# Queries and transposed maxima of four attention stages added by VectorE, not through TensorE

## The chip, the cores and the metric

The kernel runs on the 8 cores of one Trainium2 chip. Each core works on one sequence of 512 tokens by 128 features with its own copy of the weights, and no core waits for another. The time is the device time of the slowest core, in microseconds, as the median of several runs. Five engines work side by side on a core, each on its own queue in order: TensorE (PE, with its weight loads as PEld), VectorE (DVE), ScalarE (ACT), GpSimd (POOL) and SyncE (SP), which only issues transfers here.

## What is computed

One block of a transformer in fp32: causal attention with 16 heads of 8 features, then a mixture of 8 experts (top 2 by a gate) with 512 hidden features.

```python
y = _layernorm(_layernorm(x), ln_w, ln_b)
q, k, v = (einsum('bsd,hde->bhse', y, w) for w in (wq, wk, wv))
scores = q @ k.T / sqrt(8) + causal
attn = softmax(scores) @ v
x = x + attn @ wo + _layernorm(x)          # attention and its residual
z = _layernorm(x)
mask = softmax(gate(z) where it is in the top 2)
x = x + z + mean over e of (relu(z @ W1[e] + b1[e]) @ W2[e] + b2[e]) * mask[e]
```

## The kernel before

**Stages.** Attention runs in 8 stages: two halves of the queries (256 each) by four groups of 4 heads (`STAGES`, stages 0 to 3 are the first half, 4 to 7 the second). The queries of a group lie in `q1`, 32 rows to a head, its keys in `kz`, zero outside the rows of a head, so that one product of 128 rows gives one head. A stage `s` goes through these steps:

- MX (PE line 1689): scores with queries as rows, one head and one tile of 128 queries at a time, into the scores banks 0 to 2 of `shared` (from stage 4 on, three banks in turn). DVE reads each bank (line 1475), adds the causal mask and puts the negated row maximum into `qn`. In stages 4 to 7 that is a tile of 384 and one of 512 columns per head.
- NMT (PE lines 1699 and 1701): once the stage's last maximum is read, a product with the identity copies the 256 queries from `q1` into a work bank, and two products of 128 columns transpose `qn` and add it there. The maxima stand in a row of their own, where the keys have a one, so that scores from this sum come out with the maximum taken off.
- Q2 (ACT line 1324): the work bank is copied to `q2`.
- ST (PE line 1715): scores with keys as rows, from `kz` and `q2`, into two banks `st_ps` in turn. EX (ACT line 1332) writes their exponentials to `p`, and gives the bank free for the ST after the next. PM (POOL line 1239) cuts `p` on the diagonal.
- PV (PE line 1732), when PM has done all 4 heads, then OC (ACT line 1339), NT (PE line 1616, DVE lines 1490 and 1492): values, copied out, transposed, divided.

Work banks (3 and 4 of `shared` from stage 4 on) go round over all other products: NMT, NT, the spreading of keys and queries (KS and QS, PE lines 1670 and 1673, copied out by ACT in lines 1313 and 1317), and the projections. A step takes its bank when the reader of the step before in that bank is done.

**Beside attention.** The weights of the experts come in 16 pieces (W 0 to 15) through four buffers `w_raw`: SP issues the load of a piece when POOL is done with the piece four places before it (line 1178 or 1180). ACT or DVE rounds the piece to `w_hi` (lines 1344 and 1483), POOL subtracts (`w_lo`, line 1245). Between these loads SP issues 24 copies of keys into `kz` (line 1170), four for each KS, once ACT has copied that KS out. XR (POOL lines 1224 to 1231) builds the residual. Then the experts: L1 and L2 (PE lines 1783 to 1804), three products each for a chunk of 256 or 512 tokens, their relu on ACT or DVE, the remainders on POOL.

**Order.** No scheduler decides at run time. `tensor_plan`, `scalar_plan`, `vector_plan` and `pool_plan` give each step a position by rule, and the tables `TENSOR_MOVED`, `SCALAR_MOVED`, `VECTOR_MOVED` and `POOL_MOVED` put most steps at a position of their own. Each engine runs its steps sorted by position. An instruction that waits holds up everything behind it on its engine.

## Time and profile before

| | us |
|---|---|
| runs: median of 3 (lowest to highest) | 112.25 (111.72 to 112.29) |
| profiled execution | 112.44 |
| its span on the slowest core (core 0) | 110.7 |
| spans of the other cores | 109.0 to 110.6 |
| granted TensorE clock, mean of a core | 0.997 to 1.000 |

Of the 112.44 us, 110.7 lie between the first and the last instruction of the slowest core and 1.7 around them. In this trace attention proper runs from about 15 to 61 us, the experts from there to 108. The profile shows the time a matmul takes from its start to its end; neighbouring matmuls overlap, so that its share of the span counts some time twice over. "idle before" stands in brackets behind an instruction, with the one that ended it.

### The profile page before, as it was taken

What the parts mean: (1) busy time and instruction counts of PE and PEld (TensorE: products, weight loads), DVE (VectorE), ACT (ScalarE), POOL (GpSimd) and SP (SyncE); (2) the same over time, 40 slices, a digit from 0 to 9 for tenths busy, and PEclk for the clock granted to TensorE, in tenths of its full rate; (3) what the DMA queues carried; (4) which work ended last, traced back from release to release, by engine and by line L of the source; (5) the groups of instructions that cost most, each with busy time, mean ns of one, the idle gap of its engine ahead of it and who ended that gap; (6) DMA issues with size and microseconds to landing.
All of it is one profiled execution on the core that took longest, in us unless ns stands there. A gap on an engine that the chain in (4) does not pass through costs nothing.

```text
span 110.7 us, 2787 instructions; the slowest of 8 cores (109.0 to 110.7 us)
## 1 busy us (share of the span) xinstructions
PE 105.3 (95%) x852; PEld 92.2 (83%) x852; DVE 91.8 (83%) x302; ACT 78.0 (70%) x187; POOL 89.9 (81%) x117
## 2 busy tenths in 40 slices
...
DMA packets 9053, 8.07 MB, mean 73 GB/s; under 512 B 1304, under 2 KB 7504, under 8 KB 9040
## 3 DMA queue, kind: packets, MB, share of 16 engines
...
q10 hardware_dynamic: 720, 0.33, 1.4%
q8 instruction: 7, 0.11, 0.5%
q14 instruction: 6, 0.05, 0.2%
HBM read 6.84 MB, written 0.28 MB: 64 GB/s over the span
## 4 chain that ended last, share of the span: by engine, by line
PE 70%; DMA 12%; POOL 7%; SPq 3%; issue 2%; DVE 2%; ACT 2%; DVEq 0%; POOLq 0%
PE st_ps L1627 7%; PE st_ps L1715 6%; DMA junk<-masks 6%; PE pv_ps L1732 5%; PE shared L1783 5%; DMA w_raw<-in_w_dram 5%; PE shared L1689 5%; PE shared L1785 4%; PE shared L1784 4%; PE pv_ps L1804 3%; PE st_ps L1804 3%; PE pv_ps L1802 3%; PE pv_ps L1801 3%; PE st_ps L1801 3%; PE st_ps L1802 3%
## 5 line engine op out<-in xcount | busy, mean ns | idle before, releaser
L1475 DVE CUSTOM_DVE_ANT_0 junk<-shared,mask 128x384 f32<-128x384 f32 (+2 forms) x64 | 28.2, 486 | 3.7 <-PE shared L1689 2.5
L1332 ACT ACTIVATE p<-st_ps 128x384 f32<-128x384 f32 (+1 forms) x48 | 24.1, 528 | 5.0 <-PE st_ps L1715 4.6
L1245 POOL TENSOR_TENSOR w_lo<-w_raw,w_hi 128x512 fp32r<-128x512 f32 x16 | 21.0, 1319 | 2.3 <-ACT w_hi L1344 1.5
L1239 POOL TENSOR_SCALAR_AFFINE_SELECT p<-p 128x256 f32<-128x256 f32 x32 | 13.3, 433 | 6.5 <-ACT p L1332 6.5
L1689 PE MATMUL shared<-kz,q 128*128 128x512 f32 (+3 forms) x49 | 18.1, 402 | 0.1
L1715 PE MATMUL st_ps<-q,kz 128*128 128x256 f32 x96 | 18.1, 281 | 0.0
L1715 PEld LDWEIGHTS st_ps<-q,kz 128*128 128x128 f32 x96 | 15.4, 189 | 2.7 <-ACT p L1332 1.1
L1132 POOL TENSOR_TENSOR kz<-p,kz 128x256 fp32r<-128x256 f32 (+1 forms) x15 | 14.1, 961 | 1.0 <-ACT p L1377 1.0
L1783 PE MATMUL shared<-x,w_lo 128*128 128x256 f32 (+1 forms) x44 | 13.7, 312 | 0.0
L1132 POOL TENSOR_TENSOR kz<-early,kz 128x256 fp32r<-128x256 f32 x15 | 12.1, 819 | 1.4 <-DVE early L1568 1.2
L1784 PE MATMUL shared<-x,w_hi 128*128 128x256 f32 (+1 forms) x44 | 13.0, 295 | 0.0
L1785 PE MATMUL shared<-x,w_hi 128*128 128x256 f32 (+1 forms) x44 | 13.0, 295 | 0.0
L1132 POOL TENSOR_TENSOR kq<-p,q 128x256 fp32r<-128x256 f32 (+1 forms) x12 | 11.5, 972 | 0.6 <-ACT p L1377 0.6
L1732 PE MATMUL pv_ps<-p,v_op 128*32 128x256 f32 (+1 forms) x192 | 10.7, 349 | 0.3 <-POOL p L1239 0.3
L1373 ACT ACTIVATE kz<-shared,b_t 128x256 fp32r<-128x256 f32 (+1 forms) x17 | 8.5, 502 | 3.1 <-PE shared L1785 1.9
L1627 PE MATMUL st_ps<-ident 128*128 128x128 f32 x46 | 8.6, 354 | 1.6 <-POOL ident L1197 1.6
L1689 PEld LDWEIGHTS shared<-kz,q 128*128 128x128 f32 x49 | 8.7, 188 | 1.7 <-DVE qn L1475 0.9
L1627 PEld LDWEIGHTS st_ps<-ident 128*128 128x128 f32 x46 | 8.1, 267 | 1.6 <-POOL ident L1197 1.6
L1377 ACT ACTIVATE p<-shared,b_t 128x256 f32<-128x256 f32 (+1 forms) x17 | 9.0, 529 | 0.0
L1783 PEld LDWEIGHTS shared<-x,w_lo 128*128 128x128 f32 x44 | 8.3, 188 | 0.8 <-DVE early L1568 0.2
L1564 DVE TENSOR_SCALAR kz<-shared,b_t 128x256 fp32r<-128x256 f32 (+1 forms) x15 | 7.4, 495 | 1.5 <-PE shared L1785 1.4
L1784 PEld LDWEIGHTS shared<-x,w_hi 128*128 128x128 f32 x44 | 8.3, 190 | 0.3
...
## 6 DMA issues: line engine op xcount, KB each, us to landing
...
```

What stands on the lines that cost most here:

```text
L1132: engine.tensor_tensor(h_lo[n % RING][:, 0:tokens], hr[n % RING][:, 0:tokens], h_hi[n % RING][:, 0:tokens].bitcast(F32), ALU.subtract).the ...
L1239: g.affine_select(out=v, in_=v, compare_op=ALU.is_ge, fill=0.0, base=0, pattern=[[0, 2], [1, P]], channel_multiplier=-1).then_inc(p_masked, 1)
L1245: g.tensor_tensor(w_lo[:, n, part], w_raw[:, step[1] % WRAW, :], w_hi[:, n, part].bitcast(F32), ALU.subtract).then_inc(w_lo_ready, 1)
L1332: a.activation(p[:, s % 2, h, 4 * u:4 * u + w // P, :].rearrange("p b q -> p (b q)"), st_ps[:, n % 2, 0:w], ACT.Exp, scale=scale).then_inc ...
L1475: last = v.tensor_tensor_reduce(out=junk[:, n % 2, part], in0=bank_of(step)[:, part], in1=mask[:, S - w:S], op0=ALU.add, op1=ALU.min, scal ...
L1627: t.matmul(st_ps[:, 1, 0:P], ident[:, :], ident[:, :], start=True, stop=True)
L1689: last = t.matmul(bank_of(step)[:, at:at + len(heads) * w].rearrange("p (h k) -> p h k", k=w), q1[:, g, i * P:(i + 1) * P], kz[:, g, heads ...
L1715: last = t.matmul(st_ps[:, n % 2, at:at + tiles * P], kz[:, g, h, j * P:(j + 1) * P], q2[:, s % 2, first:first + tiles * P], start=True, s ...
L1732: last = t.matmul(pv_ps[R * h:R * h + R, s % 2, first:first + tiles * P], v_op[:, j, HG * g + h, :], p[:, s % 2, h, 4 * u + at // P:4 * u ...
L1783: t.matmul(bank, w1_of(w_lo, e, c), x2_hi[:, cols], start=True, stop=False)
L1784: t.matmul(bank, w1_of(w_hi, e, c), x2_lo[:, cols], start=False, stop=False)
L1785: t.matmul(bank, w1_of(w_hi, e, c), x2_hi[:, cols], start=False, stop=True).then_inc(l1_filled, 1)
```

## The change

In stages 4 to 7 (`ADDED`) NMT only transposes `qn`, and the step Q2 moves from ACT to DVE: it reads the work bank, adds the queries of `q1` and writes `q2`. Stages 0 to 3 stay as they were. A semaphore of its own (`q2_added`) tells PE that these sums are ready, and that the work bank is free.

```diff
+ADDED = [4, 5, 6, 7]
 # scalar_plan
-    ... [(HG * s - 2 + 0.65, ("Q2", s)) for s in range(1, len(STAGES))]
+    ... [(HG * s - 2 + 0.65, ("Q2", s)) for s in range(1, len(STAGES)) if s not in ADDED]
 # vector_plan
-    rules += [(HG * (s + 2) + 1 + 0.6, ("NT", s)) for s in range(LAST - 1)]
+    rules += [(HG * (s + 2) + 1 + 0.6, ("NT", s)) for s in range(LAST - 1)] + [(HG * s - 2 + 0.65, ("Q2", s)) for s in ADDED]
 # work_read
-                "NMT": (q2_ready, n + 1),
+                "NMT": q2_done(n),
+        def q2_done(s):
+            if s in ADDED:
+                return q2_added, ADDED.index(s) + 1
+            return q2_ready, sum(n not in ADDED for n in range(s + 1))
 # VectorE
+                elif k == "Q2":
+                    s = step[1]
+                    half, g = STAGES[s]
+                    work_full(dve, ("NMT", s))
+                    dve.wait_ge(st_filled, ST_AT[s - 1, 0, 0])
+                    v.tensor_tensor(q2[:, s % 2, :], bank_of(("NMT", s))[:, 0:HALF],
+                                    q1[:, g, half * HALF:half * HALF + HALF].bitcast(F32), ALU.add).then_inc(q2_added, 1)
 # TensorE, NMT
-                    t.matmul(bank[:, 0:HALF], ident_r[:, :], q1[:, g, half * HALF:half * HALF + HALF], start=True, stop=False)
+                    alone = s in ADDED
+                    if not alone:
+                        t.matmul(bank[:, 0:HALF], ident_r[:, :], q1[:, g, half * HALF:half * HALF + HALF], start=True, stop=False)
                     for i in range(2):
                         last = t.matmul(bank[:, i * P:(i + 1) * P], qn[:, s % 2, i, :, :].rearrange("p h r -> p (h r)"), ident_r[:, :],
-                                        start=False, stop=(i == 1))
+                                        start=alone, stop=alone or i == 1)
 # TensorE, ST
-                        pe.wait_ge(q2_ready, s + 1)
+                        pe.wait_ge(*q2_done(s))
 # TENSOR_MOVED, two of some 400 lines that the four tables change
-    ('MX', 0, 1, 0): -0.9098,
+    ('MX', 0, 1, 0): -0.8958,
```

All four tables are written anew, so that steps move on every engine, from the first stage to the experts. On PE, among others: QS of group 1 goes ahead of MX of stage 0, head 1 (the table line above); QS of group 2, second half, and the last ST of stage 3 go from ahead of the first MX of stage 5 to behind NMT 4; NMT 5 goes one step forward, NMT 6 two steps back; PV 5 starts one ST earlier, the last ST of stage 7 one L1 earlier.

POOL from PM of stage 3 to PM of stage 5; AFFINE_SELECT is PM, the three rows that write `rs`, `early` and `xr` are XR 1. Before:

```order
L1245 TENSOR_TENSOR w_lo<-w_raw,w_hi 128x512
L1239 AFFINE_SELECT p<-p 128x2x128 x3
L1224 TENSOR_TENSOR rs<-rs_in,half_neg 128x2
L1227 TENSOR_SCALAR early<-early,mv,rs 128x128 x2
L1231 TENSOR_TENSOR xr<-early 128x256
L1239 AFFINE_SELECT p<-p 128x2x128
L1245 TENSOR_TENSOR w_lo<-w_raw,w_hi 128x512 x2
```

XR 1 stands behind the third PM of stage 4 there, and W 5 and W 6 behind the fourth. And now, from W 4 on:

```order
L1254 TENSOR_TENSOR w_lo<-w_raw,w_hi 128x512
L1248 AFFINE_SELECT p<-p 128x2x128
L1233 TENSOR_TENSOR rs<-rs_in,half_neg 128x2
L1236 TENSOR_SCALAR early<-early,mv,rs 128x128 x2
L1240 TENSOR_TENSOR xr<-early 128x256
L1248 AFFINE_SELECT p<-p 128x2x128 x2
L1254 TENSOR_TENSOR w_lo<-w_raw,w_hi 128x512
L1248 AFFINE_SELECT p<-p 128x2x128 x3
```

XR 1 is done after the first PM of stage 4, and W 5 ahead of the fourth, which is the first of the last three.

ACT in the exponentials of stage 4; `w_hi` is W 6, `q1` is QS of group 3, second half, `q2` is Q2 5. Before:

```order
L1317 ACTIVATE q1<-shared 128x256
L1332 ACTIVATE p<-st_ps 128x512
L1344 ACTIVATE w_hi<-w_raw 128x512
L1332 ACTIVATE p<-st_ps 128x384
L1332 ACTIVATE p<-st_ps 128x512
L1324 ACTIVATE q2<-shared 128x256
L1332 ACTIVATE p<-st_ps 128x384
```

QS stands ahead of the exponential of head 2 (512), W 6 behind it. And now:

```order
L1341 ACTIVATE p<-st_ps 128x512
L1353 ACTIVATE w_hi<-w_raw 128x512
L1326 ACTIVATE q1<-shared 128x256
L1341 ACTIVATE p<-st_ps 128x384
L1341 ACTIVATE p<-st_ps 128x512
L1341 ACTIVATE p<-st_ps 128x384
```

QS is put behind W 6, and Q2 5 is gone.

DVE from the end of stage 5's maxima into stage 6's; ISA is the maximum and its result, RECIPROCAL and the row behind it are NT 1, the CAST is W 5. Before, from the last maximum of stage 5:

```order
L1475 ISA junk,qn<-shared,mask 128x512
L1475 ISA qn 128x1
L1490 RECIPROCAL rden<-shared 128x8
L1492 TENSOR_TENSOR attn<-shared,rden 128x2x32
L1483 CAST w_hi<-w_raw 128x512
L1475 ISA junk,qn<-shared,mask 128x384
L1475 ISA qn 128x1
```

And now, from W 5 on:

```order
L1500 CAST w_hi<-w_raw 128x512
L1492 ISA junk,qn<-shared,mask 128x384
L1492 ISA qn 128x1
L1492 ISA junk,qn<-shared,mask 128x512
L1492 ISA qn 128x1
L1492 ISA junk,qn<-shared,mask 128x384
L1492 ISA qn 128x1
L1507 RECIPROCAL rden<-shared 128x8
L1509 TENSOR_TENSOR attn<-shared,rden 128x2x32
L1492 ISA junk,qn<-shared,mask 128x512
L1492 ISA qn 128x1
L1446 TENSOR_TENSOR q2<-shared,q1 128x256
```

W 5 goes ahead of stage 5's last two maxima, NT 1 behind the first of stage 6, and Q2 5 comes in behind the second. Q2 4 stands likewise behind the first maximum of stage 5, Q2 6 behind the second of stage 7, and Q2 7 between XN2 and W 9, after all maxima.

## Rows read from the trace of the kernel before

**Rows 1.** The page: busy us, share of the span and instructions of each engine.

```profile
PE 105.3 (95%) x852; PEld 92.2 (83%) x852; DVE 91.8 (83%) x302; ACT 78.0 (70%) x187; POOL 89.9 (81%) x117
```

**Rows 2.** Windows: stretch and its us, busy us of each engine, clock, DMA.

```profile
31.69:36.76 5.07, 5.07 (x45) 4.12 (x44) 5.04 (x19) 4.42 (x12) 2.47 (x4) 1.00 0.49 127
36.76:42.02 5.26, 4.96 (x35) 4.09 (x39) 5.05 (x20) 4.82 (x11) 4.01 (x7) 1.00 0.31 66
42.02:50.02 8.00, 8.00 (x85) 5.93 (x77) 6.88 (x30) 5.99 (x14) 7.29 (x10) 1.00 0.50 119
...
70.00:105.00 35.00, 34.98 (x249) 32.31 (x248) 30.30 (x60) 27.14 (x65) 33.06 (x34) 1.00 0.08 32
```

**Rows 3.** Timeline of PE (start us, us, instruction, idle before): NMT 4.

```profile
31.63 0.28 PE L1699 MATMUL shared<-q,ident_r 128*128 128x256 f32 x1
31.75 0.33 PE L1701 MATMUL shared<-ident_r,qn 128*128 128x128 f32 x2
```

**Rows 4.** Groups by line and form: count, busy us, mean ns, idle before.

```profile
L1245 POOL TENSOR_TENSOR w_lo<-w_raw,w_hi 128x512 fp32r<-128x512 f32 x16 | 21.0, 1319 | 2.3 <-ACT w_hi L1344 1.5 <-DVE w_hi L1483 0.8
...
L1324 ACT ACTIVATE q<-shared 128x256 fp32r<-128x256 f32 x8 | 3.1, 386 | 0.4 <-PE shared L1701 0.3
...
L1525 DVE TENSOR_TENSOR x<-shared,x 128x256 fp32r<-128x256 f32 x2 | 0.8, 422 | 1.1 <-ACT x_t L1353 1.1
```

**Rows 5.** Timeline of DVE: idle stretches before maxima of stages 5 and 7, and behind them.

```profile
31.69 0.56 DVE L1475 CUSTOM_DVE_ANT_0 junk<-shared,mask 128x384 f32<-128x384 f32 x1 [0.52 <-issue]
...
43.39 0.69 DVE L1475 CUSTOM_DVE_ANT_0 junk<-shared,mask 128x512 f32<-128x512 f32 x1 [0.43 <-PE shared L1689]
...
46.13 0.56 DVE L1475 CUSTOM_DVE_ANT_0 junk<-shared,mask 128x384 f32<-128x384 f32 x1 [0.47 <-PE shared L1689]
...
52.03 0.42 DVE L1525 TENSOR_TENSOR x<-shared,x 128x256 fp32r<-128x256 f32 x1 [1.13 <-ACT x_t L1353]
```

**Rows 6.** Timelines of PE and DVE in stage 0: second head, and QS of group 1.

```profile
12.02 0.39 PE L1689 MATMUL shared<-kz,q 128*128 128x128 f32 x2
12.25 0.28 PE L1670 MATMUL shared<-kq,spread 128*128 128x256 f32 x1
...
12.45 0.29 DVE L1475 CUSTOM_DVE_ANT_0 junk<-shared,mask 128x128 f32<-128x128 f32 x1
```

**Rows 7.** Timeline of ACT: QS of group 3, W 6, two exponentials of stage 4.

```profile
35.66 0.38 ACT L1317 ACTIVATE q<-shared 128x256 fp32r<-128x256 f32 x1
...
36.75 0.63 ACT L1344 ACTIVATE w_hi<-w_raw 128x512 fp32r<-128x512 f32 x1 [0.22 <-DMA w_raw<-in_w_dram]
37.29 0.96 ACT L1332 ACTIVATE p<-st_ps 128x384 f32<-128x384 f32 x2
```

**Rows 8.** Timeline of SP's queue: the issue of W 6 and W 7.

```profile
31.32 2.66 SPq L1180 DMA_DIRECT2D w_raw<-in_w_dram  x2
```

**Rows 9.** Timeline of PE: last ST of stage 4, a score, first ST of stage 5.

```profile
37.86 0.40 PE L1715 MATMUL st_ps<-q,kz 128*128 128x256 f32 x2
38.10 0.45 PE L1689 MATMUL shared<-kz,q 128*128 128x512 f32 x1
38.57 0.51 PE L1715 MATMUL st_ps<-q,kz 128*128 128x256 f32 x2
```

**Rows 10.** Timelines of POOL and PE: XR 1, fourth PM of stage 4; ST, PV 4.

```profile
38.20 0.71 POOL L1224 TENSOR_TENSOR rs<-rs_in,half_neg 128x2 f32<-128x2 f32 x1
...
41.38 0.42 POOL L1239 TENSOR_SCALAR_AFFINE_SELECT p<-p 128x256 f32<-128x256 f32 x1
...
41.19 0.40 PE L1715 MATMUL st_ps<-q,kz 128*128 128x256 f32 x2
41.85 1.07 PE L1732 MATMUL pv_ps<-p,v_op 128*32 128x256 f32 x16 [0.27 <-POOL p L1239]
```

**Rows 11.** Timeline of PE: two ST of stage 6, PV 5.

```profile
48.05 0.73 PE L1715 MATMUL st_ps<-q,kz 128*128 128x256 f32 x4
48.71 1.07 PE L1732 MATMUL pv_ps<-p,v_op 128*32 128x256 f32 x16
```

More of the change, by code:

```diff
@@ L175 @@
     ('QP', 1): 3.8463,
-    ('MX', 2, 1, 0): 3.8706,
-    ('ST', 1, 0, 0): 4.0094,
-    ('VP', 0): 4.2856,
-    ('KS', 0, 256, 256): 4.5618,
-    ('ST', 1, 1, 0): 6.0486,
+    ('ST', 0, 3, 0): 3.94,
+    ('MX', 2, 1, 0): 3.9747,
+    ('ST', 1, 0, 0): 4.2769,
+    ('VP', 0): 4.7911,
+    ('KS', 0, 256, 256): 6.1865,
+    ('ST', 1, 1, 0): 6.2554,
     ('QS', 0, 256, 256): 6.3243,
-    ('MX', 2, 2, 0): 6.3703,
-    ('MX', 3, 0, 0): 6.4162,
-    ('ST', 1, 2, 0): 6.5081,
+    ('MX', 2, 2, 0): 6.3358,
+    ('ST', 1, 2, 0): 6.3473,
     ('MX', 2, 3, 0): 6.5797,
     ('PV', 0, 1): 7.05,
-    ('NMT', 2): 7.1281,
-    ('MX', 3, 1, 0): 7.3212,
-    ('ST', 1, 3, 0): 7.5143,
-    ('KS', 1, 256, 256): 8.1542,
+    ('NMT', 2): 7.0549,
+    ('MX', 3, 0, 0): 7.0597,
+    ('MX', 3, 1, 0): 7.0744,
+    ('ST', 1, 3, 0): 7.0891,
     ('VP', 1): 8.2181,
-    ('ST', 2, 0, 0): 8.2812,
+    ('KS', 1, 256, 256): 8.2447,
+    ('ST', 2, 0, 0): 8.2713,
     ('MX', 3, 3, 0): 8.427,
@@ L198 @@
     ('PV', 1, 1): 11.507,
-    ('MX', 4, 0, 0): 11.5146,
-    ('KS', 2, 256, 256): 11.5453,
+    ('MX', 4, 0, 0): 11.5606,
+    ('KS', 2, 256, 256): 11.5683,
     ('MX', 4, 0, 1): 11.576,
     ('ST', 2, 2, 0): 11.8193,
-    ('ST', 2, 3, 0): 12.0626,
-    ('MX', 4, 1, 0): 12.0692,
-    ('NMT', 3): 12.0757,
+    ('MX', 4, 1, 0): 11.9426,
+    ('ST', 2, 3, 0): 13.5613,
+    ('NMT', 3): 13.6681,
     ('MX', 4, 1, 1): 13.7749,
-    ('MX', 4, 2, 0): 13.7854,
-    ('QS', 1, 256, 256): 13.8411,
-    ('ST', 3, 0, 0): 13.8449,
+    ('MX', 4, 2, 0): 13.7775,
+    ('QS', 1, 256, 256): 13.7801,
     ('MX', 4, 2, 1): 14.0955,
-    ('QS', 2, 256, 256): 14.0955,
+    ('ST', 3, 0, 0): 14.0955,
     ('ST', 3, 1, 0): 14.0955,
@@ L221 @@
     ('NMT', 4): 15.5955,
-    ('MX', 5, 1, 0): 15.7373,
+    ('QS', 2, 256, 256): 15.6664,
+    ('ST', 3, 3, 0): 15.7726,
+    ('MX', 5, 1, 0): 15.7903,
     ('B1T',): 15.8079,
```

492 lines of the change are left out of this document (246 added, 246 removed).

## The prediction

> **What bounds the kernel now.** I read the page first, then the busy time by stretches, then the timelines of PE, DVE, ACT and POOL where one of them waits. On the page PE has the largest share, 95%, ahead of DVE with 83% and POOL with 81% [rows 1]. By stretches two limits show. With the experts (70 to 105 us) PE is busy 34.98 of 35.00 us [rows 2]: that part is PE's work laid end to end. In attention PE is busy all the time as well but for 0.3 us, and DVE beside it: 5.04 of 5.07 us while it reads the maxima of stage 5, 5.05 of 5.26 in stage 6, only 6.88 of 8.00 in stage 7 [rows 2]. So the change takes work from the engine that sets the end and gives work to one that is nearly full in just the stretch where it gets it.
>
> The Trainium skill speaks against the first half of that: "Perfetto Trace Analysis", section Identifying the Most-Contended Engine, says that the busy share of matmuls is no good measure of how near PE is to its limit, and wants the share of weight loads instead, which is 83% here, no more than DVE's. By that rule PE has slack, the matmuls taken from it are worth nothing, and DVE's additions count in full; that result is the second rival below. The trace agrees that a matmul's own time overstates it: the identity product lasts 0.28 us, but the next one starts 0.12 after it [rows 3]. So I price PE by starts, not by durations.
>
> **What the change removes.** Four identity products. NMT 4 starts its first at 31.63 and its second at 31.75 [rows 3], so each is worth 0.12 us of PE, 4 x 0.12 = 0.48 in all. Off ACT go four copies of 386 ns [rows 4], 4 x 0.39 = 1.5 us; ACT is not full, and this counts only where ACT is waited for.
>
> **What it adds.** Four additions on DVE, from a PSUM bank and SBUF into 256 columns. The trace has none of that line, but the same form twice, 422 ns [rows 4]: 4 x 0.42 = 1.7 us. Each waits for its NMT with the next maxima (for Q2 7: W 9 and the rounding of x2) queued behind it; PE waits for those maxima with its scores banks and with the next NMT. From below each costs nothing, from above 0.42. One at a time:
>
> - Q2 4 stands behind the first maximum of stage 5. DVE is idle for 0.52 us ahead of that maximum at 31.69 [rows 5], because PE is busy with other things first. One QS (two products of 0.12 each, like those of NMT [rows 3]) and one ST (0.24 [rows 9]) have been moved behind NMT 4, so PE issues this score about 0.4 earlier and the idle time closes by as much. That covers 0.42. I take nothing.
> - Q2 5 falls into the stretch with 5.05 of 5.26 busy [rows 2]: half of it has cover there, and 0.2 runs on as lateness of DVE until the 0.43 of idle time ahead of 43.39 [rows 5]. PE feels it only if it wants a scores bank in between. I take nothing, with 0.42 as the upper end.
> - Q2 6 has the 0.47 ahead of 46.13, and Q2 7 the 1.13 ahead of 52.03 [rows 5]. Nothing for both.
>
> If these covers do not open where the additions stand, each costs its 0.42.
>
> **What is moved, and where the saving is lost.** At the start, QS of group 1 goes ahead of the second head's scores in stage 0. These start at 12.02 and the QS at 12.25 [rows 6]; DVE takes the maximum at 12.45, right behind the scores, so the swap makes DVE, NMT 0 and the first exponentials 0.23 us later. I take that as lost again before 37 us, and here is why. ACT waits 0.22 us for W 6, which starts at 36.75 [rows 7]; the load was issued at 31.32, and SP had been issuing back to back before it [rows 8], so this landing does not move with PE. In the changed order the QS of group 3 stands behind W 6. It took ACT from 35.66 to 35.92, as far as the trace shows 0.26 to 0.38 [rows 7]. So the next exponential starts at 37.29 + 0.27 = 37.56, the last ST of stage 4, which needs its bank, comes at about 38.1 in place of 37.86, and the score after it at 38.3. The first ST of stage 5, at 38.57 before [rows 9], lands at 38.6: its old wait for `q2` is filled by the new wait. NMT 4 and NMT 5, 0.24 of the 0.48, and the 0.23 at the start both vanish in front of this point. Sum up to here: 0, with -0.24 and +0.25 as ends.
>
> **PV 4.** At 41.85 PE waits for POOL: 0.27 idle, 0.66 from the ST before it in place of 0.24 [rows 9, 10]. POOL did XR 1 from 38.20 to 41.38 and only then the fourth PM [rows 10]. In the changed order these 3.2 us lie behind the first PM, where POOL has time: it is busy 2.47 of 5.07 us in that stretch [rows 2]. W 5 (1.32 us [rows 4]) has come ahead of the fourth PM instead, so that this PM comes 3.2 - 1.3 = 1.9 earlier, if nothing else holds it. The wait goes: between 0.27 and 0.42, I take -0.3. Next late would be DVE with the maxima, which the room of stage 7 takes up.
>
> **The rest of attention.** NMT 6 gives its 0.12. PV 5 starts 0.66 us after two ST that need 2 x 0.24 [rows 9, 11], so 0.18 of wait for PM; POOL's W 8 has been moved behind it, and one ST as well. But in front of NMT 7 and the second layer norm DVE's chain ends last, and that chain moves up only with what PE gains before 46 us, -0.3 - 0.12. So of PV 5 I count nothing, and of NMT 7 its 0.12. The last ST of stage 7 goes ahead of an L1, and the last PM and PV 7 with it; -0.1, between 0 and -0.3, the price of an L1 of three products at 0.12.
>
> **The experts.** The same matmuls in another order on an engine that is full [rows 2]: 0, with 0.2 either way.
>
> **Sum.** 0 - 0.3 - 0.12 - 0.12 - 0.1 = -0.64, so 112.44 - 0.64 = 111.8 for the profiled execution. Its 112.44 is 0.19 above the median of the runs, 112.25, and less 0.64 that is **111.6**, 0.6% below.
>
> **Rivals.**
>
> *The saving is swallowed throughout.* As at W 6, the 0.12s end in front of something that has not moved: W 5 now stands in front of the fourth PM and can hold PV 4 as XR 1 did, and the start's 0.23 may not be taken back. For it speaks that every engine but ACT is full somewhere between 31 and 50 us [rows 2]; against it, that POOL has half its time free ahead of XR 1's old place. Of PV 4 nothing is left, and NMT 6 and 7 pay for the start: -0.24 + 0.23, about 112.2.
>
> *DVE becomes the bound: slower.* The place is stages 5 and 6, where DVE is idle for 0.24 us in 10.33 [rows 2]. If PE comes to stage 5's first score no earlier than now, the 0.52 stays idle, and Q2 4, Q2 5 and Q2 6 stand in a queue that is never empty; three scores banks let PE run ahead by three matmuls only, and then each addition delays it. It decides from the point where DVE finishes a maximum later than PE wants its bank. Price 3 x 0.42 + 0.23 at the start - 0.3 at PV 4 - 0.12 = +1.1, so 113.3. For it speaks the 5.04 of 5.07; against it, that PE gets to that score earlier by the new order, and that stage 7 has 1.1 us free. This is also what the skill's rule would make of it.
>
> *More than I count.* All four 0.12, PV 4 at 0.42, the wait of the first ST of stage 5 (0.47 from the score before it, where an ST of as many columns needs 0.24 [rows 9]: 0.2), PV 5's 0.18 and PV 7's 0.2: -1.5, and 110.8. It needs W 6 to land sooner, and SP's back-to-back issue [rows 8] speaks against that.
>
> **How the numbers follow.** What a measurement of this kernel can tell from no change is about 0.5%, 0.56 us, so 111.7 to 112.8 counts as within. The forecast has 0.40, spread over 111.2 to 111.9, of which 0.34 lies faster and 0.06 within. Swallowed: 0.31, within. DVE bound: 0.18, slower. More: 0.11, faster. That makes 0.45 faster, 0.37 within, 0.18 slower. The range starts at 110.8, the case of more, and ends at 112.9, between the swallowed case and the 113.3 of the DVE case, so that some 0.13 above and 0.05 below are left out. Forecast and more are on one side with 0.45; the forecast's own range is 111.2 to 111.9.
>
> **What would show it.** Right: in the changed trace PE starts the first of NMT's two products where three stood, 0.12 shorter; DVE's idle time ahead of stage 5's first maximum is 0.1 or less, and the additions take 0.42; ACT starts the exponential behind QS and W 6 at 37.5 or later and the first ST of stage 5 comes no earlier than now; PE has no idle time in front of PV 4; the first L2 comes 0.5 to 0.7 earlier. Wrong: PE waiting in stages 5 and 6 for DVE's maxima in front of scores, an addition that waits in DVE's queue with maxima ready behind it, or experts that differ by more than 0.2 us.

## The result and the profile after

The changed kernel takes 113.58 us (median of 4 runs, 113.55 to 113.75) where the kernel before took 112.27 beside it: ratio 1.0132, interval 1.0099 to 1.0164. It is slower by 1.3 us, where 0.65 faster was forecast, and it lies above the range. The profiled execution took 113.55 us; its slowest core, core 2, has a span of 111.8. (Ratios here and below are formed from undisturbed executions alone, while the trace of e2, of which medians over the cores are used, is of a disturbed one with core 2 at a clock of 0.985; a difference in us is the ratio less 1, times 112.3.)

The page's line of busy time, which answers to [rows 1], and the stretches that answer to [rows 2] (stretch and its us, busy us of each engine, clock, DMA):

```profile
PE 104.0 (93%) x848; PEld 90.6 (81%) x848; DVE 94.5 (85%) x306; ACT 77.8 (70%) x183; POOL 88.8 (79%) x117
```

```profile
31.54:36.57 5.03, 5.03 (x39) 4.19 (x41) 5.03 (x17) 4.49 (x12) 3.67 (x6) 1.00 0.47 121
36.57:41.96 5.39, 5.39 (x50) 4.41 (x42) 5.10 (x20) 4.80 (x12) 5.26 (x9) 1.00 0.27 68
41.96:49.86 7.90, 7.90 (x83) 5.64 (x76) 7.40 (x31) 6.37 (x13) 5.79 (x8) 1.00 0.37 102
70.00:105.00 35.00, 34.26 (x246) 31.92 (x245) 30.52 (x60) 27.71 (x65) 31.98 (x34) 1.00 0.08 32
```

PE has four instructions fewer and 1.3 us less of busy time, DVE 2.7 more. DVE is now busy 5.03 of 5.03 us in stage 5. And the stretch of the experts, in which PE was idle for 0.02 us before, has 0.74 us of idle time: on this core that alone is more than the predicted gain.

**Where PE's time went.** Busy time doesn't show PE's small waits, since overlapping matmuls fill them in the trace. So I took every step of PE from its first instruction's start to the next step's start, and called what goes beyond the usual of its kind a wait (the usual: the lower sixth of these distances in both kernels, 0.29 us for an NMT with the identity product, 0.17 without). Medians over the 8 cores, in us; "to L1 7" runs from the first score of stage 0 to L1 7, around which both orders do the same steps, "behind" from there to OT, the last transposition:

| kernel | work to L1 7 | waits: to NMT 0 | NMT 3 to 4 | 4 to 5 | 5 to 6 | 6 to 7 | 7 to L1 7 | all to L1 7 | behind |
|---|---|---|---|---|---|---|---|---|---|
| before | 41.17 | 1.27 | 0.47 | 0.80 | 1.28 | 1.22 | 1.32 | 8.50 | 2.27 |
| after | 40.69 | 1.48 | 0.93 | 1.03 | 1.24 | 1.20 | 1.69 | 9.71 | 2.97 |

(Between NMT 0 and NMT 3 all kernels of this document wait 2.14 to 2.19; work behind is 42.76 in all.) The work fell by 0.48, as predicted: four times 0.12. But PE waits 1.21 us more ahead of L1 7 and 0.70 more behind it. Less the 0.48 that is 1.4 us, close to the measured 1.3. Five places make it up: the start, stage 3, the stretch from NMT 4 to NMT 5 (0.23, taken apart by e1 and e2 below), the one from NMT 7 to L1 7, and the experts. NMT 6 stands three steps later in the new order, behind AT 0, a score and an ST, so what PE waits at these counts with 5 to 6 after and with 6 to 7 before. And "behind" is the least steady column, since its waits fall on some cores only: kernels with the new order of the experts have 2.56 to 3.48 there, those with the old one 2.25 to 2.62.

*The start: 0.21.* The scores' wait for DVE behind the QS that was put ahead of them; NMT 0 comes 3.58 us after the first score in place of 3.38.

*Stage 3: 0.46.* The timeline of PE (start us, us, instruction), where three scores of stage 4, PV 2, an ST, two scores of stage 5, NMT 4, QS and an ST follow each other:

```profile
28.89 0.92 PE L1706 MATMUL shared<-kz,q 128*128 128x512 f32 x3
29.95 0.86 PE L1751 MATMUL pv_ps<-p,v_op 128*32 128x256 f32 x16
30.74 0.44 PE L1734 MATMUL st_ps<-q,kz 128*128 128x256 f32 x2
31.02 0.62 PE L1706 MATMUL shared<-kz,q 128*128 128x384 f32 x2
31.48 0.33 PE L1720 MATMUL shared<-ident_r,qn 128*128 128x128 f32 x2
31.65 0.33 PE L1687 MATMUL shared<-kq,spread 128*128 128x256 f32 x1
```

NMT is 0.17 from start to start, 0.12 less than in [rows 3]. But PV 2 starts 1.06 us after scores that need about 0.65. The chain of waits at that place says for what: for OC 1 (line 1348), which on ACT stands behind an exponential and a QS copy.

```profile
28.77 0.49 ACT p L1341
29.26 0.28 ACT q L1326
29.53 0.28 ACT o_sb L1348
29.82 0.14 issue
29.95 0.86 PE pv_ps L1751 x16
```

So the first scores of stage 5 come at 31.02, although some 0.4 us of work has been moved behind them, and DVE's idle time ahead of the first maximum, 0.52 in [rows 5], is still 0.38 (timeline of DVE, idle before in brackets; the second row is the addition Q2 4):

```profile
31.54 0.56 DVE L1492 CUSTOM_DVE_ANT_0 junk<-shared,mask 128x384 f32<-128x384 f32 x1 [0.38 <-issue]
...
32.03 0.42 DVE L1446 TENSOR_TENSOR q<-shared,q 128x256 fp32r<-128x256 f32 x1
32.36 0.68 DVE L1492 CUSTOM_DVE_ANT_0 junk<-shared,mask 128x512 f32<-128x512 f32 x1
```

The addition takes what the similar row of [rows 4] took, and all four alike, though three of them start beside an operation of POOL (minimum, median, maximum in ns):

```profile
L1446 DVE TENSOR_TENSOR q<-shared,q x4: 420/422/424, 32.0 to 50.6; 128x256 fp32r<-128x256 f32 x4
```

From its start to the next maximum's it costs DVE 0.33 us.

*PV 4*, on the other hand, hardly waits any more, against [rows 10]: it starts 0.33 us behind the ST's start, since POOL is done with XR 1 at 39.0 (timelines of POOL, then of PE).

```profile
38.28 0.74 POOL L1240 TENSOR_TENSOR xr<-early 128x256 f32<-128x256 f32 x1
...
41.46 0.40 PE L1734 MATMUL st_ps<-q,kz 128*128 128x256 f32 x2
41.79 1.07 PE L1751 MATMUL pv_ps<-p,v_op 128*32 128x256 f32 x16
```

*From NMT 7 to L1 7: 0.37.* Of these 0.21 stand right behind NMT 7 (0.35 in place of 0.14), in front of X2T 0, the transposition that waits for DVE's second layer norm; the rest lies behind it.

*The experts: 0.70,* mainly in two waits. From L2 17 to MKT 1, which transposes the gate's result, PE takes 0.35 us on six cores before, and 0.77 or more on all cores now. After, core 2 (PE, DVE, POOL; `m_tok` is the last step of the gate, `kz<-p,kz` a remainder):

```profile
77.60 0.38 PE L1823 MATMUL st_ps<-kz,w_hi 128*128 128x256 f32 x1 [0.74 <-DVE kz L1141]
...
75.79 0.82 DVE L1571 SCALAR_TENSOR_TENSOR m_tok<-gsel,gsum 128x16 f32<-128x16 f32 x1
76.53 1.01 DVE L1141 TENSOR_TENSOR kz<-p,kz 128x256 fp32r<-128x256 f32 x1
...
75.28 1.29 POOL L1254 TENSOR_TENSOR w_lo<-w_raw,w_hi 128x512 fp32r<-128x512 f32 x1
76.53 0.73 POOL L1141 TENSOR_TENSOR kq<-p,q 128x256 fp32r<-128x256 f32 x1
```

Before, core 0:

```profile
75.90 0.26 DVE L1554 SCALAR_TENSOR_TENSOR m_tok<-gsel,gsum 128x16 f32<-128x16 f32 x1
76.08 0.41 DVE L1132 TENSOR_TENSOR kz<-p,kz 128x256 fp32r<-128x256 f32 x1
...
74.52 1.61 POOL L1132 TENSOR_TENSOR kq<-p,q 128x256 fp32r<-128x256 f32 x2
```

The same two operations take 0.82 and 1.01 us in place of 0.26 and 0.41, and both end shortly behind the POOL operation that was running when they started (76.57, 77.26). The second wait is in front of OT. L2 55 to OT takes 0.46 to 0.54 on all cores before, and 1.07 or 1.08 on four cores now, 0.43 to 0.55 on the other four. On the four, DVE's sum of 512 columns has started under POOL's last remainder:

```profile
105.81 1.06 DVE L1614 TENSOR_TENSOR attn<-attn,o_sb 128x512 f32<-128x512 f32 x1
...
104.00 2.32 POOL L1141 TENSOR_TENSOR kz<-p,kz 128x256 fp32r<-128x256 f32 x3
...
108.09 0.41 PE L1633 MATMUL shared<-ident,attn 128*128 128x128 f32 x2 [0.57 <-DVE attn L1614]
```

POOL ends at 106.32, the sum at 106.87. On the cores without that wait the sum starts under the remainder before the last, with at most 0.17 us of it left, and takes 0.69 to 0.72; there it is POOL's last remainder that lasts longer, 1.18 to 1.26 in place of 0.73.

### The profile page after: what moved, and what is told of

The parts are those of the page before. It is cut to its first block, busy times and chain, and to the rows that moved or that the text cites. A ratio compares the mean times of both kernels' runs of the same rounds, so it can differ in the third digit from the quotient of the medians.

```text
span 111.8 us, 2779 instructions; the slowest of 8 cores (109.8 to 111.8 us)
## 1 busy us (share of the span) xinstructions
PE 104.0 (93%) x848; PEld 90.6 (81%) x848; DVE 94.5 (85%) x306; ACT 77.8 (70%) x183; POOL 88.8 (79%) x117
## 4 chain that ended last, share of the span: by engine, by line
PE 69%; DMA 11%; DVE 10%; issue 5%; ACT 1%; ACTq 1%; DVEq 0%
PE st_ps L1734 10%; PE shared L1706 10%; PE pv_ps L1751 8%; DMA junk<-masks 6%; DMA wqkv_s<-in_wqkv_dram 5%; PE shared L1802 4%; PE shared L1803 4%; PE shared L1804 4%; PE shared L1633 3%; PE st_ps L1823 2%; DVE attn L1614 2%; PE shared L1687 2%; PE st_ps L1821 2%; DVE o_sb L1610 2%; PE st_ps L1820 2%
## 5 line engine op out<-in xcount | busy, mean ns | idle before, releaser
L1706 PE MATMUL shared<-kz,q 128*128 128x512 f32 (+3 forms) x49 | 17.0, 397 | 0.4 <-DVE qn L1492 0.4
L1141 POOL TENSOR_TENSOR kq<-p,q 128x256 fp32r<-128x256 f32 (+1 forms) x12 | 11.0, 931 | 1.8 <-DVE p L1585 1.2
L1644 PE MATMUL st_ps<-ident 128*128 128x128 f32 x46 | 7.4, 318 | 1.6 <-POOL ident L1206 1.6
L1614 DVE TENSOR_TENSOR attn<-attn,o_sb 128x256 f32<-128x256 f32 (+1 forms) x11 | 8.2, 750 | 0.4
```

The lines of the kernel that those rows point to most:

```text
L1141: engine.tensor_tensor(h_lo[n % RING][:, 0:tokens], hr[n % RING][:, 0:tokens], h_hi[n % RING][:, 0:tokens].bitcast(F32), ALU.subtract).the ...
L1614: v.tensor_tensor(y_sum[:, cols], y_sum[:, cols], masked[:, cols], ALU.add).then_inc(y_ready, 1)
L1706: last = t.matmul(bank_of(step)[:, at:at + len(heads) * w].rearrange("p (h k) -> p h k", k=w), q1[:, g, i * P:(i + 1) * P], kz[:, g, heads ...
```

## The experiments

The waits of PE in the kernels below, as in the table above:

| kernel | work to L1 7 | to NMT 0 | NMT 3 to 4 | 4 to 5 | 5 to 6 | 6 to 7 | 7 to L1 7 | all to L1 7 | behind | ratio to before (interval) |
|---|---|---|---|---|---|---|---|---|---|---|
| e1 | 40.69 | 1.27 | 0.46 | 1.21 | 1.39 | 1.33 | 1.47 | 9.28 | 2.26 | 1.0004 (0.9975 to 1.0033) |
| e2 | 41.17 | 1.48 | 0.94 | 0.94 | 1.24 | 1.20 | 1.56 | 9.50 | 3.48 | 1.0203 (1.0160 to 1.0246) |
| e3 | 40.69 | 1.27 | 0.93 | 1.02 | 1.24 | 1.21 | 1.69 | 9.56 | 3.01 | 1.0083 (1.0055 to 1.0111) |
| e4 | 40.69 | 1.48 | 0.93 | 1.02 | 1.24 | 1.20 | 2.00 | 10.02 | 2.62 | 1.0093 (1.0066 to 1.0121) |
| e5 | 40.69 | 1.48 | 0.96 | 1.44 | 1.23 | 1.20 | 1.69 | 10.15 | 2.69 | 1.0165 (1.0113 to 1.0217) |
| e6 | 41.17 | 1.27 | 0.47 | 0.80 | 1.07 | 1.22 | 1.32 | 8.30 | 2.26 | 0.9972 (0.9940 to 1.0005) |
| e7 | 40.81 | 1.28 | 0.47 | 0.79 | 1.38 | 1.34 | 1.48 | 8.88 | 2.59 | 0.9996 (0.9964 to 1.0027) |
| e8 | 40.69 | 1.28 | 0.96 | 1.44 | 1.24 | 1.20 | 2.01 | 10.32 | 2.26 | 1.0098 (1.0060 to 1.0137) |
| e9 | 40.69 | 1.48 | 0.76 | 1.08 | 1.24 | 1.21 | 1.70 | 9.60 | 2.56 | 1.0104 (1.0072 to 1.0136) |
| e10 | 40.69 | 1.48 | 0.93 | 1.02 | 1.24 | 1.20 | 1.70 | 9.72 | 1.75 | 1.0009 (0.9976 to 1.0042) |
| e11 | 41.17 | 1.28 | 0.69 | 0.79 | 1.07 | 1.22 | 1.32 | 8.51 | 2.27 | 0.9999 (0.9974 to 1.0024) |
| e12 | 40.69 | 1.28 | 0.68 | 1.22 | 1.12 | 1.23 | 1.48 | 9.14 | 2.27 | 0.9993 (0.9970 to 1.0017) |
| e13 | 41.17 | 1.27 | 0.47 | 0.79 | 1.27 | 1.23 | 2.16 | 9.34 | 3.45 | 1.0178 (1.0144 to 1.0213) |
| e14 | 40.69 | 1.48 | 0.66 | 1.02 | 1.24 | 1.20 | 1.69 | 9.49 | 3.44 | 1.0142 (1.0103 to 1.0181) |
| e15 | 40.81 | 1.27 | 0.48 | 0.79 | 1.12 | 1.23 | 1.48 | 8.50 | 2.25 | 0.9984 (0.9961 to 1.0007) |
| e16 | 40.69 | 1.48 | 0.93 | 1.03 | 1.24 | 1.20 | 1.69 | 9.71 | 2.69 | 1.0095 (1.0059 to 1.0131) |
| e17 | 40.69 | 1.48 | 0.93 | 1.02 | 1.24 | 1.20 | 1.69 | 9.70 | 3.13 | 1.0095 (1.0061 to 1.0129) |
| e18 | 40.69 | 1.48 | 0.93 | 1.03 | 1.24 | 1.20 | 1.69 | 9.72 | 2.85 | 1.0097 (1.0068 to 1.0127) |

The time is that of the slowest core, and which core that is depends on waits that fall on some cores only; so the ratio says whether a time differs, and the waits say where.

### The additions or the order: e1, e2

e1 has the tables of the kernel before, and of the change only what it computes and where:

```diff
+ADDED = [4, 5, 6, 7]
 # VECTOR_MOVED of the kernel before
+    ('Q2', 4): 15.019,
+    ('Q2', 5): 19.5,
+    ('Q2', 6): 24.0,
+    ('Q2', 7): 27.9387,
```

> The order of the kernel before on every engine, with the additions alone: Q2 4 to 7 on DVE where the changed kernel has them among the maxima, NMT without its identity. Theory A (DVE's additions set the loss): the chain of maxima from the first of stage 5 to NMT 7 carries three additions of 0.33 us from start to start with little idle time to hide them, so PE comes to L1 7 some 0.3 to 0.6 us later after NMT 0 than before, and the time is 112.5 to 113.0. Theory B (the new order sets the loss, the additions by themselves give their 0.12 us each): L1 7 comes 0.1 to 0.5 earlier, and the time is 111.8 to 112.2.

e2 has the tables of the changed kernel, and computes as the kernel before:

```diff
-ADDED = [4, 5, 6, 7]
+ADDED = []
 # SCALAR_MOVED of the changed kernel
+    ('Q2', 4): 12.93,
+    ('Q2', 5): 21.41302,
-    ('EX', 4, 3, 1): 21.413,
+    ('EX', 4, 3, 1): 21.41305,
+    ('Q2', 6): 23.5,
+    ('Q2', 7): 27.41,
```

> The changed kernel's order, without the additions: NMT has its identity product again and ACT copies Q2 4 to 7, at the first place behind each NMT. Theory A: without 1.0 us of additions on DVE, PE comes to L1 7 earlier than in the changed kernel by 0.3 us or more although NMT is longer by 0.12 four times; 112.3 to 113.0. Theory B: the order keeps its loss and NMT's 0.48 comes on top where PE is the limit; 113.5 to 114.0.

As a time, the additions alone change nothing that can be measured; the order alone costs 2.0%, more than either range for e2 had. (The places of the four copies on ACT in e2 were chosen for this run; what they cost counts with the order.) Theory B holds for the order, but not for the additions: they don't give their 0.12 each, and L1 7 comes 0.30 later in e1, the lower end of theory A. There the work falls by 0.48 and the waits rise by 0.78: 0.41 between NMT 4 and NMT 5, and 0.11, 0.11 and 0.15 in the three stretches behind. In the last three the saving has only become a wait. In the first, 0.12 of the 0.41 is that too, and 0.3 is Q2 4 itself: DVE's idle time stays 0.52 ahead of the first maximum, the addition comes behind it, and every later maximum of stage 5 is 0.33 later (timeline of DVE, core 3 of e1).

```profile
31.34 0.56 DVE L1496 CUSTOM_DVE_ANT_0 junk<-shared,mask 128x384 f32<-128x384 f32 x1 [0.52 <-issue]
...
31.82 0.42 DVE L1450 TENSOR_TENSOR q<-shared,q 128x256 fp32r<-128x256 f32 x1
32.16 0.68 DVE L1496 CUSTOM_DVE_ANT_0 junk<-shared,mask 128x512 f32<-128x512 f32 x1
```

In the new order the additions help: from e2 to the changed kernel the work falls by 0.48 and the waits to L1 7 rise by 0.21 only, 0.09 of it between NMT 4 and NMT 5, nothing in the two stretches behind, and 0.13 between NMT 7 and L1 7. So Q2 4 costs little there, although DVE's idle time ahead of the first maximum is 0.38 in both. In e1 PE waits 0.37 in front of the score of stage 5, head 2; the new order has a QS and two more ST between NMT 4 and that score, which is perhaps why, but no run takes it apart.

### One stage's addition less, XR 1 alone, and both: e7, e6, e15

e7 is e1 without the addition of stage 4; e6 is the kernel before with one step of POOL moved; e15 is both.

```diff
 # e7, e15
+ADDED = [5, 6, 7]
 # e6, e15: POOL_MOVED of the kernel before
-    ('XR', 1): 19.5138,
+    ('XR', 1): 17.9,
```

> The kernel before's order with the additions in stages 5, 6 and 7 alone; stage 4 stays on TensorE and ACT. If the whole price of the additions in that order is Q2 4's place behind the first maximum of stage 5, NMT 4 to NMT 5 takes 5.9 us again in place of 6.24, and L1 7 comes as before or up to 0.2 earlier; 112.0 to 112.3. Rival: the other additions then cost as well, since DVE's chain has less room ahead of them; L1 7 0.2 to 0.4 later than before; 112.5 to 112.7.

> The kernel before with one step of POOL moved: XR 1 behind the first PM of stage 4 in place of the third, as the changed kernel has it; nothing else. The prediction's term for PV 4: its wait of 0.3 to 0.4 us goes and L1 7 comes 0.3 earlier; 111.9 to 112.0. Rival: DVE's queue is full there, PE only waits at the next score in place of PV 4, L1 7 comes as before; 112.2 to 112.4.

> The kernel before with XR 1 of POOL early and the additions of stages 5, 6 and 7 on DVE; stage 4 as before. If XR 1 is worth 0.2 and the additions, once POOL no longer holds PV 4, give 0.1 to 0.2 between NMT 5 and NMT 7: 111.8 to 111.9, below both kernels. Rival: DVE's queue takes back what XR 1 gives; 112.1 to 112.3.

Without Q2 4 the wait between NMT 4 and NMT 5 is 0.79 again: its 0.3 is the whole price of the additions in that order, as the theory for e7 says. XR 1 takes 0.21 out of the wait between NMT 5 and NMT 6, and L1 7 comes 0.20 earlier: PV 4's wait was on the path, at two thirds of the predicted 0.3; the rival for e6, that DVE takes it back, falls. And with XR 1 early two of the three savings are kept: from e6 to e15 the waits rise by 0.05 between NMT 5 and 6 and by 0.01 between NMT 6 and 7, where 0.12 of work is gone each, but by 0.16 between NMT 7 and L1 7. Work to L1 7 and waits together are 49.31 in e15, 49.47 in e6, 49.67 before. As times, 0.9984 and 0.9972 both hold 1 in their intervals: no version here is shown to beat the kernel before.

### The start: e3

```diff
 # TENSOR_MOVED of the changed kernel
-    ('QS', 1, 0, 256): -0.8978,
+    ('QS', 1, 0, 256): -0.8945,
```

> The changed kernel with one step of PE put back: QS of group 1 behind the scores of stage 0, head 1. If the 0.21 us that MX 0 to NMT 0 grew by is carried to the end: NMT 0 comes 0.2 earlier behind the first score, the distances behind it stay, and the time is 113.3 to 113.4. Rival: a later wait that doesn't move takes it back (W 6, or DVE), so that PE comes to L1 7 as now, and 113.5 to 113.7.

The 0.21 goes, the stretches behind take back no more than 0.05 of it (2.19 of wait between NMT 0 and NMT 3 for 2.14), and L1 7 comes 0.15 earlier: most of what the start loses is carried on, and the rival falls. The ratio falls from 1.0132 to 1.0083, more than 0.15 us would make, but the two intervals overlap.

### Stage 3: e5, e9, e14, e11, e12

```diff
 # e5: TENSOR_MOVED of the changed kernel
-    ('QS', 2, 256, 256): 15.6664,
+    ('QS', 2, 256, 256): 14.09555,
-    ('ST', 3, 2, 0): 14.5612,
+    ('ST', 3, 2, 0): 14.1,
-    ('ST', 3, 3, 0): 15.7726,
+    ('ST', 3, 3, 0): 14.3,
 # e9: SCALAR_MOVED of the changed kernel
-    ('OC', 1): 12.7604,
+    ('OC', 1): 12.55,
 # e14: SCALAR_MOVED, TENSOR_MOVED of the changed kernel
-    ('OC', 1): 12.7604,
+    ('OC', 1): 12.62,
-    ('EX', 2, 3, 0): 12.6321,
+    ('EX', 2, 3, 0): 12.55,
-    ('ST', 2, 3, 0): 13.5613,
+    ('ST', 2, 3, 0): 11.93,
```

> The changed kernel with three steps of PE put back as before: QS of group 2, second half, and the third and fourth ST of stage 3 ahead of PV 2 and so of the first score of stage 5. Theory (PE stands 0.37 us in front of PV 2 with nothing to do, since this work was moved behind it): the wait is filled, NMT 4 keeps its place or comes 0.1 later, but the work behind it is 0.3 to 0.4 us less, so that L1 7 comes 0.2 to 0.4 earlier; 113.2 to 113.4. Rival (DVE's queue of maxima and additions sets stages 5 to 7 whatever PE does before): DVE starts stage 5's first maximum no earlier, L1 7 comes as in the changed kernel; 113.5 to 113.7.

> The changed kernel with one step of ACT moved: OC 1 ahead of Q2 3 in place of behind QS 1. Theory: PE's 0.37 us in front of PV 2 is a wait for OC 1, which stands behind an exponential and a copy on ACT; with it early, PV 2 starts 0.3 earlier, the first score of stage 5 too, and since DVE then starts its maxima earlier the 0.3 reaches L1 7; 113.2 to 113.4. Rival: ACT's exponentials behind OC 1 come later by as much, or DVE doesn't use the time; L1 7 as in the changed kernel, 113.5 to 113.7.

> The changed kernel with the fourth ST of stage 2 and its exponential put back (ST ahead of the scores of stage 4, head 1, EX ahead of Q2 3) and OC 1 in ACT's idle time behind Q2 3. Theory: PE's waits between NMT 3 and NMT 4, 0.93 us against 0.47 before, come from ACT's exponentials of stages 2 and 3 standing late; with these back NMT 4 comes 0.3 to 0.45 earlier after NMT 3 and L1 7 as much; 113.0 to 113.2. Rival: ACT is late there because of the work that it has by then, or because ST 3 is held behind PV 2; NMT 4 gains no more than the 0.17 that OC 1 alone gave; 113.3 to 113.4.

e5 refutes its theory, and its rival too. The work put back ahead of NMT 4 makes NMT 4 0.44 later, 4.68 us behind NMT 3 in place of 4.24, and NMT 5 follows at the same 6.29: DVE's idle time ahead of the first maximum opens to 0.83, and PE then waits for the maxima, 1.44 in place of 1.03. So the move of these steps behind NMT 4 does close DVE's idle time, as the prediction has it, by 0.45. In the changed kernel 0.38 stay open all the same: without the move it is 0.83 (e5), 0.31 more than in the kernel before, whose PE does the same steps ahead of that score but has not lost 0.46 in stage 3. OC 1 early (e9) gives back 0.17 of that, with the exponential and the ST (e14) 0.27; L1 7 comes 0.11 and 0.22 earlier. Yet e14's ratio is no lower than that of the changed kernel: behind L1 7 it waits 3.44 in place of 2.97, with the experts in the same order. The other 0.2 of stage 3's wait stays unexplained.

e11 and e12 are the kernel before with XR 1 early and OC 1 ahead of stage 3's exponentials, without and with the four additions:

```diff
 # SCALAR_MOVED of the kernel before
-    ('OC', 1): 12.9,
+    ('OC', 1): 12.38,
```

> The kernel before with two steps moved and no addition: XR 1 of POOL as in the last series, and OC 1 of ACT ahead of the exponentials of stage 3, where ACT stood still for 0.59 us. If both waits of PE are on the path: NMT 6 0.2 earlier as with XR 1 alone, and NMT 4 0.1 to 0.15 earlier; 111.8 to 111.9. Rival: only XR 1 counts; 111.9 to 112.1.

> The same two moves, and the additions of stages 4 to 7 on DVE in the order of the kernel before. If Q2 4 behind the first maximum of stage 5 costs its 0.3 whenever DVE has idle time ahead of that maximum only: 0.2 to 0.3 slower than without the additions, 112.0 to 112.2. If an earlier PV 2 closes that idle time: no slower than without; 111.8 to 111.9.

In that order an early OC 1 makes NMT 4 0.22 later, which neither expectation of e11 has. With the additions (e12) the wait between NMT 4 and NMT 5 is 0.43 longer, and with 0.48 less work L1 7 comes 0.15 later than in e11, near the first expectation of e12; the times are the same.

### The experts: e4, e13, e10

e4 is the changed kernel with the experts' steps (58 positions of PE, 8 of ACT, 16 of DVE, 6 of POOL) as before, but for two pairs of neighbours on DVE and POOL; e13 is the kernel before with these steps as in the changed kernel. Two of the lines of e4:

```diff
 # POOL_MOVED, TENSOR_MOVED
-    ('HL', 22): 53.7858,
+    ('HL', 22): 52.5863,
-    ('L1', 55): 77.5731,
+    ('L1', 55): 77.5453,
```

> The changed kernel with the order of the experts (L1, L2, their relu, remainders, sums, the second half's projection and gate, the last weights) as in the kernel before. If the experts' new order costs time by itself (DVE's sums and remainders held while POOL works, the late sum in front of the last transposition): from L1 7 to the last product 0.4 to 1.0 us less, attention as now, and 112.6 to 113.2. Rival: the experts are only late because attention hands over late, and 113.4 to 113.7.

> The kernel before with the changed kernel's order of the experts and nothing else: attention and its steps as before, no additions. If that order by itself brings DVE's sums and remainders under POOL's work: the attention up to NMT 7 as before, from L1 7 to the last product 0.4 to 0.8 us more than before, 112.6 to 113.0. Rival (only the moment at which the changed attention hands over does it): experts as before, 112.1 to 112.4.

Behind the old attention the new order of the experts costs 1.8%: 1.18 us of wait behind L1 7, and 0.84 ahead of it, where the first L1 run. That is more than the 0.8 of its theory. So the order by itself does it, and the rival for e13 falls. Put back (e4), it gains 0.35 behind L1 7 and loses 0.31 ahead of it; the ratio falls by 0.4%, less than the theory for e4 had, and its interval overlaps that of the changed kernel.

e8 is the changed kernel with the edits of e3, e5 and e4 together. Expected were 112.7 to 112.9 if their prices add up, 113.0 to 113.3 if one wait takes over what another frees, and less than 112.25 if the additions gain once the order is right. With 1.0098 it comes to 113.4, so that all three miss. Behind L1 7 it waits as the kernel before does (2.26), but L1 7 comes 1.34 later than there, with the 1.44 of e5 between NMT 4 and NMT 5 and the 2.01 of e4 behind NMT 7. Putting these three parts back therefore doesn't bring attention back; what holds it then was not taken apart further.

e10 measures what POOL's work does to DVE. It is the changed kernel with POOL's remainders of the experts cut to 8 columns, so that it leaves most of that subtraction out:

```diff
-            tokens = CHUNKS[n][4]
+            tokens = CHUNKS[n][4] if LO_ON[n] == "vector" else 8
```

> The changed kernel with POOL's remainders of the experts cut to 8 columns; it leaves out the rest of these subtractions. Theory (DVE's operations with both inputs in SBUF stand still while POOL works): DVE's sums of 256 columns take 0.42 to 0.46 everywhere in place of up to 1.5, the selection of the gate 0.26 to 0.4 in place of 0.82, and L1 7 to the last product takes 45.9 or less in place of 46.7; 112.6 to 113.0. Rival (the sums are long for another reason, or the experts are late by PE's order): the long sums stay, and less than 0.3 is won.

1.4 us are won by the ratios (1.0132 to 1.0009). Ahead of L1 7 PE waits as in the changed kernel, behind it 1.75 us in place of 2.97. Three waits go: 0.6 in front of X2T 1, 0.4 in front of MKT 1 and, in the median, 0.3 in front of OT. In each PE waits for a result of DVE and not for a remainder of POOL, so that a wait of PE for POOL itself doesn't explain the gain. The first of them the kernel before has too, and so more is won than the experts had lost: X2T 1 waits for the second layer norm (core 2 of the changed kernel, then core 4 of e10).

```profile
68.19 1.09 DVE L1536 TENSOR_SCALAR xr<-x,mv,rs 128x128 f32<-128x128 f32 x2
69.43 0.41 PE L1633 MATMUL shared<-ident,xr 128*128 128x128 f32 x2 [0.67 <-DVE xr L1536]
...
67.52 0.60 DVE L1537 TENSOR_SCALAR xr<-x,mv,rs 128x128 f32<-128x128 f32 x2
68.53 0.38 PE L1634 MATMUL shared<-ident,xr 128*128 128x128 f32 x2
```

On every core of the changed kernel one of these two operations takes 0.76 to 0.83 us, and 0.33 to 0.36 in e10. The sums of the experts in e10 (DVE, then POOL; core 4):

```profile
80.78 1.56 DVE L1615 TENSOR_TENSOR attn<-attn,o_sb 128x256 f32<-128x256 f32 x1
...
86.85 0.42 DVE L1615 TENSOR_TENSOR attn<-attn,o_sb 128x256 f32<-128x256 f32 x1
...
80.77 1.29 POOL L1255 TENSOR_TENSOR w_lo<-w_raw,w_hi 128x512 fp32r<-128x512 f32 x1
...
87.25 0.42 POOL L1142 TENSOR_TENSOR kz<-p,kz 128x8 fp32r<-128x8 f32 x1 [0.77 <-ACT p L1387]
```

A sum of the same form takes 0.42 us where POOL is idle as it starts, and 1.56 where it starts 0.01 behind one of POOL's splits of a weight, 1.29 long; it ends 0.28 behind it. The expectation that all sums become short missed for that reason: the splits were left as long as they were. The last sum of 512 takes 0.69 on all cores, and L2 55 to OT 0.43 to 0.52.

The Trainium skill has this on the page "SBUF — State Buffer", section Who interferes with whom: a VectorE instruction with two inputs in SBUF and a GpSimd instruction that reads SBUF contend for one read interface, and the lock on it is exclusive. The trace agrees: the sums and remainders shown, with both inputs in SBUF, end behind POOL's operation, while the additions of this change, which read one input from PSUM, take 419 to 425 ns on all cores. The layer norm above is held with one tensor and columns of scalars as its inputs, so two tensors are not the only case.

### Two steps of the experts: e16, e17, e18

```diff
 # e16, e18: POOL_MOVED of the changed kernel (HL 22 then comes ahead of W 13)
-    ('W', 13): 53.5477,
+    ('W', 13): 53.85,
 # e17, e18: TENSOR_MOVED, VECTOR_MOVED of the changed kernel
-    ('L1', 54): 77.5344,
+    ('L1', 54): 77.5275,
-    ('L1', 55): 77.5731,
+    ('L1', 55): 77.529,
-    ('HID', 55): 88.9414,
+    ('HID', 55): 86.6656,
```

> The changed kernel with two neighbours on POOL exchanged: the remainder of hidden chunk 22 ahead of the split of W 13, as in the kernel before. If POOL's 1.29 us for W 13 hold DVE's selection of the gate (0.82 us in place of 0.26) and with it the last product ahead of MKT 1: L2 17 to MKT 1 takes 0.35 to 0.55 in place of 0.78 us on every core, and the time falls by 0.3 to 0.5, to 113.1 to 113.3. Rival: the shorter split of chunk 22 holds it as well, or the next wait takes the gain; 113.5 to 113.6.

> The changed kernel with the last two L1 one L2 earlier, and their relu on DVE one place earlier, as before. If the wait in front of the last transposition (L2 55 to OT 1.08 us on four cores in place of 0.46) comes from DVE's late sum of 512 columns, which POOL's last remainder holds: 0.46 to 0.55 on all cores, and 113.0 to 113.3. Rival: the sum stays under POOL's work by another step; 113.5 to 113.6.

> Both edits together. If these two waits are all that the experts lose: L1 7 to the last product 45.9 to 46.1 us as in the kernel before, and 112.6 to 112.9. If the moments shift so that other sums fall under POOL's work: 113.1 or more.

One exchange of neighbours on POOL takes L2 17 to MKT 1 from 0.77 and more to 0.40 to 0.42 on all cores, and 0.28 out of the median wait behind L1 7 (DVE, then PE, core 4 of e16):

```profile
75.65 0.45 DVE L1573 SCALAR_TENSOR_TENSOR m_tok<-gsel,gsum 128x16 f32<-128x16 f32 x1
76.02 0.41 DVE L1143 TENSOR_TENSOR kz<-p,kz 128x256 fp32r<-128x256 f32 x1
...
76.54 0.34 PE L1825 MATMUL st_ps<-kz,w_hi 128*128 128x256 f32 x1
76.72 0.38 PE L1787 MATMUL shared<-ident,m_tok 128*8 128x128 f32 x2
```

That the gate's last step was held by the split of W 13 is thereby shown. The other wait isn't explained by the place of the last L1: with them back (e17) five cores still wait 1.06 in front of OT. That the time of e17 lies in its theory's range is chance, since PE waits no less behind L1 7 (3.13). e18 is no better than e16, as its second expectation has it. Which cores do changes from kernel to kernel, and with it the slowest core's time. What sets the moment at which that sum starts stays open.

## Why the prediction was wrong

**The removed products: right.** 0.12 each, 0.48 of work less.

**The price of an addition: right** (422 ns, 0.33 from start to start on DVE). **Its cover: the step failed for Q2 4, though it cost little.** The step read "the idle time closes by as much. That covers 0.42. I take nothing." The work moved behind NMT 4 does close 0.45 of idle time (e5), but PE lost 0.46 in stage 3, in front of that score, so that 0.38 stayed open. These 0.46 stand nowhere in the sum: the prediction had looked at stage 5 and not at the new order of the stage ahead of it. Q2 4 itself costs 0.3 in the order of the kernel before (e1, e7), and in the new order at most 0.09 of wait (e2 to the changed kernel), so that "nothing" was nearly right there by luck, with the idle time still open. Q2 5 to Q2 7 cost no more than what their NMT saves (e7).

**"NMT 6 gives its 0.12": right in the new order; NMT 7 its 0.12: wrong.** From e2 to the changed kernel the waits from NMT 5 to 6 and from 6 to 7 stay 1.24 and 1.20, so NMT 6 keeps its saving, and so does NMT 5, which the prediction had as lost. NMT 7's became a wait of 0.13: PE has to wait for the second layer norm behind it in any case. In the order of the kernel before all three became waits, of 0.10 to 0.16 (e1, e7).

**"I take that as lost again before 37 us": wrong.** The size was right, 0.21 for 0.23. But W 6 no longer makes ACT wait. The exponential behind it starts at 37.57 as forecast, only that nothing in front of it had slack to give (ACT: W 6, QS, exponentials, with no idle time ahead of W 6):

```profile
36.79 0.62 ACT L1353 ACTIVATE w_hi<-w_raw 128x512 fp32r<-128x512 f32 x1
37.31 0.38 ACT L1326 ACTIVATE q<-shared 128x256 fp32r<-128x256 f32 x1
37.57 1.54 ACT L1341 ACTIVATE p<-st_ps 128x384 f32<-128x384 f32 x3
```

The first ST of stage 5 comes 0.7 us later behind the first score than before (27.96 us on core 3; 27.24 on core 5 before), where the sum up to there was 0.

**PV 4: right, at 0.2 in place of 0.3** (e6). **The rest of attention: wrong.** Not -0.1, but 0.37 us more of wait between NMT 7 and L1 7, of which 0.24 come with the order alone (e2) and 0.13 with the additions.

**The experts, "0, with 0.2 either way": the largest single miss.** Same matmuls, but 0.70 us more of wait behind L1 7. The prediction read from [rows 2] that PE sets the pace there and took any order as equal; the gate's result and the sums reach PE through DVE, whose steps that read from SBUF alone can be held while POOL works (e10, e16). The size is a median, and moves with the cores on which the waits fall.

**The rivals.** "DVE becomes the bound" named a time, 113.3, near the measured one, and its first condition came true in part (the idle time stayed). Its mechanism carries 0.3 in the order of the kernel before and at most 0.09 in the new one, not three times 0.42, so that its time is near by luck. The Trainium skill's rule behind it ("Perfetto Trace Analysis", section Identifying the Most-Contended Engine), that a matmul share says little of PE's limit, holds here: with 93% busy the changed kernel's PE waits 12.7 us by the table.
